# A four-layer sequence kernel on 8 cores: decay product on ScalarE, convolution sums in PSUM, float32 second layer

## The chip, the cores and the metric

One Trainium2 chip, all 8 of its cores in two dies of four; each core computes 4 of the 32 sequences and needs nothing from another. The time of a run is the device time of the slowest core in microseconds (us). In what follows PE is TensorE's matmul, PEld its weight load, DVE VectorE, ACT ScalarE, POOL GpSimd and SP the queue that issues most transfers.

## The reference

x is (32 sequences, 256 steps, 256 features), cond is (32, 256). Four layers, each added to its input (shortened):

```python
# layer 0: recurrence over time, started from cond
h = tanh(x_t @ Wx.T + h @ Wh.T)                       # the step before is added: x = x + hs
# layer 1: spiking units, a = clip(alpha, exp(-1/5), exp(-1/25)), V without its diagonal
u = a * (u - s) + (1 - a) * (x_t @ W.T + s @ V)
s = (u > 1)                                           # x = x + s
# layer 2: two shared units (SiLU) and 8 experts (GELU), the top 2 of them gated
shared = sum_e (silu(x @ s_w1[e].T) * (x @ s_w3[e].T)) @ s_w2[e].T / 2
routed = sum_e gate_e * gelu(x @ r_w1[e].T) @ r_w2[e].T
x = x + (shared + routed) / 4
# layer 3: convolution over 32 time steps with cond as taps, then a linear state
conv = conv_b + sum_k x_pad[:, k:k+L] * cond[k]
state = decay * state + dt * softplus(B) * (x @ Ws)   # B, C = conv @ Wp
x = x + (tanh(C) * state) @ Wo
```

## The kernel before

Features lie on the 128 partitions (two halves, `KD = 2`), tokens (4 per time step) along the free axis. All five engines run one program over slots g = 0 to 315 (`SLOTS`). Slot g holds step g of layer 0's recurrence (`rnn_step`, L546) and step s = g - 10 of the spikes (`spike_step`, L576); these two chains end with slot 266, after which only the parts of layers 2 and 3 are left. The order on each engine is the order in which its loop issues (PE L688, ACT L772, DVE L1002, POOL L1139); only semaphores tie the engines.

One step of the chains: PE sums into `rnn_bank`; ACT takes tanh twice, as float16 high half and exact (L777, L778); DVE makes the low half (L1019), for which PE's next step waits. PE sums the spikes' input into `spike_bank`; DVE subtracts `minus_kept` (L1010, the membrane `u_mem`, which lies in the PSUM bank `dve_bank`), compares (L1013, `spikes`), makes the low half of h, and then multiplies the membrane by `minus_a`, minus the decay (L1024, `minus_kept` for the next step). The order within the slot is thus L1010, L1013, L1019, L1024, then everything else that DVE has in that slot.

Layer 2 runs in 9 chunks of tokens (64, seven of 128, 64), 12 units each: 4 shared ones (256 of the 1024 hidden features) and 8 experts. `moe_order` (L117) writes the parts down: four hidden parts of a shared unit or two of an expert, each followed by the two output parts (`mt` = 0, 1) of the unit four (at the end six) before; `moe_slots` (L136) spreads them evenly over slots, some 1.75 parts a slot, three a slot in the last chunk, which begins at slot 285. A float32 product is made of float16 halves in three passes: high x high, high x low, low x high, so six matmuls a part. The weights are loaded in 14 stages of 1024 columns into 7 buffers (SP, L506) and split in 56 pieces of 256 columns (`pieces_at`, L197; five pieces in four slots, the last in slot 50): ACT makes the high half (L783), DVE (L1044) or, every fourth, POOL (L1174, L1176) the low one. For a shared unit ACT takes tanh of half the first product (L803), DVE makes SiLU (L1053) and multiplies by the second product (L1068) into `hid`; an expert has gelu on ACT (L807) and the gate on POOL (L1190). Then ACT copies `hid` to `hid_hi` (L815, in the slots `HIGH_AT`), DVE subtracts it for `hid_lo` (L1073, in the slots `LOW_AT`), and PE sums the second layer of all units into `y_bank` (`output_part`, L615).

Layer 3's convolution runs on groups of chunks (192, 256, 128, 128, 128 and 192 tokens), 64 tap products each, 32 to a feature half. DVE makes some with a running sum (`tap`, L953 to L976, in the slots of `tap_slots`, L221); ACT makes others (L830) for POOL to add (L1201, in `SUMMED_AT`); 22 of the last group are folded into weights on ACT (L833) for PE (L645). `tap_slots` gives DVE a budget of 700 ns a slot and takes off what it holds the slot to need otherwise: 69 ns + 25/24 ns a column for SiLU, product and `hid_lo`. `free_slots` (L247) does the same for ACT, with `hid_hi` in it. DVE's running sums lie in `dve_bank` behind the membrane, so 256 columns for the first feature half, 248 for the second:

```python
        u_mem = view(dve_bank, B)
        conv_sums = [dve_bank[:, KD * B:KD * B + 2 * P], dve_bank[:, KD * B + 2 * P:]]
...
                total = conv_sums[kd][:, 0:n] if n <= conv_sums[kd].shape[1] else conv[q % 2][:, kd, 0:n]
```

When a group's taps are done POOL adds the two sums (`MERGE_AT`), PE projects them in float32 (`project`, L647, three slots later, `PROJECT_AT`), and ACT copies out four results (L758 to L763). After the last group follow the scan, the output product (`outputs`, L673) and the stores.

Of the kernel before, what the change touches and what calls it, by code (L numbers as in the profile page):

```python
# [23 lines left out]
P = 128  # L24
# [37 lines left out]
SHARED_COLS, ROUTED_COLS = 3 * UNIT_COLS, 2 * UNIT_COLS  # L62
# [7 lines left out]
REST_BEFORE, X_REST_BEFORE = 3, 4  # L70
# [140 lines left out]

def bank_uses():
# [8 lines left out]
def tap_slots():  # L221
# [3 lines left out]
    for q, (a, b) in enumerate(GROUPS):  # L225
        cost = 130 + sum(CHUNK_TOKENS[a:b]) * 25 // 24
        slots.append([])
        for _ in range(GROUP_TAPS[q] if q < LAST_GROUP else OWN_EARLY):
            while room < cost or g <= X3_AT[b - 1 if q < LAST_GROUP else b - 2]:
                g += 1  # L230
                late = sum(336 if n < UNITS * (CHUNKS - 1) else 187 for _, n, _ in moe_at(g)) or 600
                wide = [n for n in units_at(W1_AT, g - 2) + units_at(HIDDEN_AT, g - 2) if n % UNITS < SHARED_UNITS] + units_at(LOW_AT, g)
# [14 lines left out]
def free_slots(first, last, cost, every, n):  # L247

    slots, g = [], first
    while len(slots) < n:  # L250
        copies = sum(CHUNK_TOKENS[u // UNITS] * 2 for u in units_at(W1_AT, g - 1)) + sum(CHUNK_TOKENS[u // UNITS] * 2 + 45 for u in units_at(HIGH_AT, g))
# [37 lines left out]
def build(nc: bass.Bass, x_t: bass.AP, logs_w: bass.AP, small_w: bass.AP, big_w: bass.AP, out_t: bass.AP, gates_dram: bass.AP):  # L289
    with ExitStack() as ctx:  # L290
# [31 lines left out]
        w_split = [sb(f"w_split{j}", [P, BIG_COLS], F16) for j in range(2)]  # L322
        wx_split = [sb(f"wx_split{j}", [P, KD, D], F16) for j in range(2)]
# [15 lines left out]
        u_start, minus_kept = sb("u_start", [P, KD, B]), sb("minus_kept", [P, KD, B])  # L339
# [47 lines left out]
        u_mem = view(dve_bank, B)  # L387
        conv_sums = [dve_bank[:, KD * B:KD * B + 2 * P], dve_bank[:, KD * B + 2 * P:]]
# [8 lines left out]
        stage_hi, stage_lo = sem("stage_hi"), sem("stage_lo")  # L397
# [97 lines left out]
        def _(sp):  # L495
# [30 lines left out]
        def _(pe):  # L526
# [88 lines left out]
            def output_part(n, mt):  # L615
                c, m = divmod(n, UNITS)
                base = unit_at(n) + (2 if m < SHARED_UNITS else 1) * UNIT_COLS
                if mt == 0:
                    weights(c, base + UNIT_COLS)
                    pe.wait_ge(hid_lo_done, n + 1)  # L620
# [5 lines left out]
                last = products(ps_y[:, mt, tokens], [  # L626
                    (w_split[a][:, base + f * D + mt * P:base + f * D + (mt + 1) * P], split[b][:, f, tokens])
                    for f in range(2) for a, b in PASSES], first=m == 0 and mt == 0)
# [142 lines left out]

# [504 lines left out]
```

## Time and profile before

| | |
|---|---|
| median of 3 runs | 388.8 us (388.39 to 388.9) |
| the profiled execution's own time | 388.83 us |
| its span, first to last instruction, on the slowest core | 386.8 us (others from 382.5) |
| busy: PE, PEld | 349.1 us (90%), 332.8 us (86%) |
| busy: DVE, ACT, POOL | 306.2 (79%), 212.7 (55%), 218.5 us (56%) |
| chain that ended last | PE 65%, DVE 22%, issue 5%, DMA 4%, ACT 2% |
| end of the two chains of steps (slot 266) | 331 us |

All rows are of one execution, of the slowest core, with times from the start of its span. A busy share averages over stretches in which different engines are the limit. A matmul's record runs until its result is written, long after the next one may start, so the distance of starts, not the mean duration, is what a row of matmuls costs. The same holds in small on ACT and DVE, where records overlap by about 0.1 us. In the chain that ended last DVE has most of 334 to 348 us, PE nearly all of 348 to 360.

### The profile page before, as it was taken

What the parts mean: (1) busy time and instruction counts of PE and PEld (TensorE: products, weight loads), DVE (VectorE), ACT (ScalarE), POOL (GpSimd) and SP (SyncE); (2) the same over time, 40 slices, a digit from 0 to 9 for tenths busy, and PEclk for the clock granted to TensorE, in tenths of its full rate; (3) what the DMA queues carried; (4) which work ended last, traced back from release to release, by engine and by line L of the source; (5) the groups of instructions that cost most, each with busy time, mean ns of one, the idle gap of its engine ahead of it and who ended that gap; (6) DMA issues with size and microseconds to landing.
All of it is one profiled execution on the core that took longest, in us unless ns stands there. A gap on an engine that the chain in (4) does not pass through costs nothing.

```text
span 386.8 us, 22308 instructions; the slowest of 8 cores (382.5 to 386.8 us)
## 1 busy us (share of the span) xinstructions
PE 349.1 (90%) x8918; PEld 332.8 (86%) x8918; DVE 306.2 (79%) x1778; ACT 212.7 (55%) x993; POOL 218.5 (56%) x409
## 2 busy tenths in 40 slices
PE   0679988999999999999999988899999998979896
PEld 0567877999999999999999888889899996979785
DVE  1568698769556899975578799999788989998884
ACT  4355566534665355456553754556555563775915
POOL 1666647812542276438733686668545664896750
PEclk9999999999999999999999999999999999998999
DMA  4997400001100100020002000020001000110003
GB/s 100 264 318 249 158 5 31 7 3 27 38 4 3 59 4 4 6 59 4 4 3 59 4 3 5 3 59 3 3 5 59 4 4 5 56 31 3 3 2 108
DMA packets 6822, 17.12 MB, mean 44 GB/s; under 512 B 1728, under 2 KB 3008, under 8 KB 6720
## 3 DMA queue, kind: packets, MB, share of 16 engines
q1 hardware_dynamic: 6544, 15.44, 13.4%
q8 instruction: 71, 1.16, 1.3%
q10 hardware_dynamic: 144, 0.27, 0.2%
q14 instruction: 31, 0.25, 0.2%
q0 software_dynamic: 32, 0.00, 0.0%
HBM read 14.62 MB, written 1.08 MB: 41 GB/s over the span
## 4 chain that ended last, share of the span: by engine, by line
PE 65%; DVE 22%; issue 5%; DMA 4%; ACT 2%; SPq 0%; DVEq 0%; ACTq 0%
PE rnn_bank L532 20%; PE hid_bank L532 19%; PE spike_bank L532 14%; PE y_bank L532 13%; DVE dve_bank L976 4%; DVE hid_lo L1073 4%; DMA rows<-big_w 3%; DVE dve_bank L1010 2%; DMA small<-small_w 1%; DVE h_split L1019 1%; DVE w_split L1044 1%; DVE minus_kept L1024 1%; DVE spikes L1013 1%; DVE conv L976 1%; DVE act_g L1053 1%
## 5 line engine op out<-in xcount | busy, mean ns | idle before, releaser
L532 PE MATMUL rnn_bank<-h_split,wh_split 128*128 128x40 f16 (+3 forms) x3060 | 132.0, 182 | 16.3 <-DVE h_split L1019 10.4
L532 PEld LDWEIGHTS rnn_bank<-h_split,wh_split 128*128 128x128 f16 x3060 | 110.1, 98 | 26.1 <-DVE h_split L1019 15.0
L532 PE MATMUL hid_bank<-stream_split,w_split 128*128 128x128 f16 (+1 forms) x1728 | 119.8, 214 | 2.4 <-DVE act_g L1053 2.4
L777 ACT ACTIVATE h_split<-rnn_bank 128x8 f16<-128x8 f32 x255 | 45.1, 177 | 137.1 <-PE rnn_bank L532 135.6
L532 PEld LDWEIGHTS hid_bank<-stream_split,w_split 128*128 128x128 f16 x1728 | 92.7, 98 | 2.7 <-DVE act_g L1053 2.5
L532 PE MATMUL spike_bank<-spikes,v_split 128*128 128x40 f16 (+3 forms) x2040 | 92.0, 180 | 2.6 <-DVE spikes L1013 1.5
L532 PE MATMUL y_bank<-hid_hi,w_split 128*128 128x128 f16 (+1 forms) x864 | 90.6, 214 | 1.6 <-DVE hid_lo L1073 0.8
L1010 DVE TENSOR_TENSOR dve_bank<-spike_bank,minus_kept 128x8 f32<-128x8 f32 x256 | 43.5, 170 | 53.5 <-PE spike_bank L532 51.0
L1190 POOL TENSOR_TENSOR hid<-hid,gates_all 128x256 f32<-128x256 f32 (+1 forms) x72 | 59.6, 830 | 37.1 <-ACT hid L807 22.6
L1201 POOL TENSOR_TENSOR tap_sum<-tap_sum,tap_product 128x128 f32<-128x128 f32 (+2 forms) x114 | 64.8, 580 | 26.4 <-ACT tap_product L830 26.2
L532 PE MATMUL y_bank<-hid_lo,w_split 128*128 128x128 f16 (+1 forms) x432 | 74.5, 214 | 0.0
L532 PEld LDWEIGHTS spike_bank<-spikes,v_split 128*128 128x128 f16 x2040 | 70.6, 97 | 3.8 <-DVE spikes L1013 2.4
L532 PEld LDWEIGHTS y_bank<-hid_hi,w_split 128*128 128x128 f16 x864 | 66.1, 98 | 2.7 <-issue 1.4
L976 DVE SCALAR_TENSOR_TENSOR dve_bank<-stream,small,dve_bank 128x128 f32<-128x128 f32 (+2 forms) x195 | 66.1, 379 | 0.0
L1073 DVE TENSOR_TENSOR hid_lo<-hid,hid_hi 128x256 f16<-128x256 f32 (+1 forms) x108 | 52.4, 486 | 0.8 <-ACT hid_hi L815 0.8
L830 ACT ACTIVATE tap_product<-stream,small 128x128 f32<-128x128 f32 (+2 forms) x114 | 48.4, 434 | 0.1
L815 ACT ACTIVATE hid_hi<-hid 128x256 f16<-128x256 f32 (+1 forms) x108 | 41.9, 390 | 10.1 <-DVE hid L1068 7.5
L778 ACT ACTIVATE rnn_bank<-rnn_bank 128x8 f32<-128x8 f32 x255 | 44.2, 173 | 0.0
L1019 DVE TENSOR_TENSOR h_split<-rnn_bank,h_split 128x8 f16<-128x8 f32 x255 | 39.2, 154 | 6.1 <-ACT rnn_bank L778 6.1
L1024 DVE TENSOR_TENSOR minus_kept<-dve_bank,minus_a 128x8 f32<-128x8 f32 x256 | 41.7, 163 | 0.4
L532 PEld LDWEIGHTS y_bank<-hid_lo,w_split 128*128 128x128 f16 x432 | 41.6, 98 | 0.0
L1013 DVE SCALAR_TENSOR_TENSOR spikes<-spike_bank,minus_kept 128x8 f16<-128x8 f32 x256 | 39.3, 154 | 0.2 <-issue 0.2
(146 smaller groups left out, 437.1 us busy)
## 6 DMA issues: line engine op xcount, KB each, us to landing
rows<-big_w SPq DMA_DIRECT2D x14, 512.0 KB, 10.4
gates_all<-gates_scratch SPq DMA_DIRECT2D x7, 512.0 KB, 4.1
stream<-x_t SPq DMA_DIRECT2D x1, 896.0 KB, 16.5
small<-small_w SPq DMA_DIRECT2D x1, 772.0 KB, 6.1
small<-small_w SPq DMA_DIRECT2D x1, 571.0 KB, 13.1
gates_all<-gates_scratch SPq DMA_DIRECT2D x2, 256.0 KB, 3.3
out_t<-stream SPq DMA_DIRECT2D x2, 256.0 KB, 2.5
small<-small_w SPq DMA_DIRECT2D x1, 384.0 KB, 5.4
```

The source lines that it names most:

```text
L532: last = nc.tensor.matmul(out, w, v, start=first and j == 0, stop=j == len(pairs) - 1, skip_group_check=True)
L777: nc.scalar.activation(h_split[0][:, :, step(g + 1)], at, ACT.Tanh, scale=1.0 / W_SCALE).then_inc(h_hi_done, 1)
L778: nc.scalar.activation(h_exact_of(g + 1), at, ACT.Tanh, scale=1.0 / W_SCALE).then_inc(h_ready, 1)
L830: nc.scalar.activation(to[:, kd, 0:n], stream[:, kd, at:at + n], ACT.Copy, scale=taps[:, kd, k:k + 1]).then_inc(product_done, 1)
L976: ins = nc.vector.scalar_tensor_tensor(out, window, taps[:, kd, k:k + 1], total, ALU.mult, ALU.add)
L1010: nc.vector.tensor_tensor(u_mem, sums, minus_kept[:], ALU.subtract).then_inc(membrane, 1)
L1013: nc.vector.scalar_tensor_tensor(spikes[:, :, step(s)], sums, W_SCALE, minus_kept[:], ALU.subtract, ALU.is_gt).then_inc(spiked, 1)
L1019: nc.vector.tensor_tensor(h_split[1][:, :, step(g + 1)], h_exact_of(g + 1), h_split[0][:, :, step(g + 1)], ALU.subtract).then_inc(h_lo_don ...
L1024: nc.vector.tensor_tensor(minus_kept[:], u_mem, minus_a[:], ALU.mult).then_inc(kept, 1)
L1073: nc.vector.tensor_tensor(hid_lo[n % SPLITS][:, :, tokens], hid[n % HIDS][:, :, tokens], hid_hi[n % SPLITS][:, :, tokens], ALU.subtract).t ...
L1190: nc.gpsimd.tensor_tensor(hid[n % HIDS][:, :, tokens], hid[n % HIDS][:, :, tokens], gate, ALU.mult).then_inc(gated, 1)
L1201: nc.gpsimd.tensor_tensor(to, to, tap_product[a % 2][:, kd, 0:n], ALU.add).then_inc(product_added, 1)
```

## The change

Three edits in one. (1) DVE's product of membrane and decay (L1024) goes to ACT, as two ACTIVATEs with a scale from a pointer (one a feature half), the last that ACT issues in a slot; `minus_kept` gets two buffers and `u_mem` moves to SBUF. (2) `dve_bank` now holds only the convolution's sums, 256 columns for either half. (3) The shared units' second layer is taken in float32: its weights come unsplit by a transfer of their own (1 MB, ahead of stage 5), `hid` is not split, and each output part is two float32 matmuls instead of six float16 ones. What split these weights and this `hid` falls away, 12 stages and 48 pieces are left, and the waits that freed `hid`'s buffers now ask for the sum (`summed`) where the unit is a shared one. The two planners no longer count a shared unit's `hid_lo` and `hid_hi`, so taps and tap products move some slots forward.

```diff
-SHARED_COLS, ROUTED_COLS = 3 * UNIT_COLS, 2 * UNIT_COLS
+SHARED_COLS, ROUTED_COLS = 2 * UNIT_COLS, 2 * UNIT_COLS
-REST_BEFORE, X_REST_BEFORE = 3, 4
+REST_BEFORE, X_REST_BEFORE, LAST_LAYERS_BEFORE = 3, 4, 5
+def halved_at(table, g):
+    return [n for n in units_at(table, g) if n % UNITS >= SHARED_UNITS]
...  tap_slots
-... if n % UNITS < SHARED_UNITS] + units_at(LOW_AT, g)
+... if n % UNITS < SHARED_UNITS] + halved_at(LOW_AT, g)
...  free_slots
-... for u in units_at(HIGH_AT, g))
+... for u in halved_at(HIGH_AT, g))
...  build
+        shared_last = sb("shared_last", [P, SHARED_UNITS * UNIT_COLS])
-        u_start, minus_kept = sb("u_start", [P, KD, B]), sb("minus_kept", [P, KD, B])
+        u_start, u_mem = sb("u_start", [P, KD, B]), sb("u_mem", [P, KD, B])
+        minus_kept = [sb(f"minus_kept{j}", [P, KD, B]) for j in range(2)]
-        u_mem = view(dve_bank, B)
-        conv_sums = [dve_bank[:, KD * B:KD * B + 2 * P], dve_bank[:, KD * B + 2 * P:]]
+        conv_sums = [dve_bank[:, kd * 2 * P:(kd + 1) * 2 * P] for kd in range(KD)]
+        def wait_hid(engine, n):
+            m = n - HIDS
+            if m >= 0 and is_shared(m):
+                engine.wait_ge(summed, m + 1)
+            elif m >= 0:
+                engine.wait_ge(hid_lo_done, routed_before(m) + 1)
...  SP
+                if j == LAST_LAYERS_BEFORE:
+                    sp.dma_start(shared_last[:], last_w).then_inc(last_loaded, 16)
...  PE, output_part
-                    pe.wait_ge(hid_lo_done, n + 1)
+                    if is_shared(n):
+                        if n == 0:
+                            pe.wait_ge(last_loaded, 16)
+                        pe.wait_ge(evacuated, shared_before(n) + 1)
+                    else:
+                        weights(c, base + UNIT_COLS)
+                        pe.wait_ge(hid_lo_done, routed_before(n) + 1)
+                if is_shared(n):
+                    at = m * UNIT_COLS + mt * P
+                    last = products(ps_y[:, mt, tokens], [
+                        (shared_last[:, at + f * D:at + f * D + P], hid[n % HIDS][:, f, tokens]) for f in range(2)], first=m == 0 and mt == 0)
...  ACT, last in the slot
+            def keep(s):
+                act.wait_ge(membrane, s + 1)
+                for k in range(KD):
+                    nc.scalar.activation(minus_kept[(s + 1) % 2][:, k, :], u_mem[:, k, :], ACT.Copy, scale=minus_a[:, k, 0:1]).then_inc(kept, 1)
...
-                for n in units_at(HIGH_AT, g):
-                    if is_shared(n):
-                        act.wait_ge(evacuated, shared_before(n) + 1)
-                    else:
-                        act.wait_ge(gated, routed_before(n) + 1)
+                for n in halved_at(HIGH_AT, g):
+                    act.wait_ge(gated, routed_before(n) + 1)
...
+                if 0 <= s < T - 1:
+                    keep(s)
...  DVE
-                total = conv_sums[kd][:, 0:n] if n <= conv_sums[kd].shape[1] else conv[q % 2][:, kd, 0:n]
+                total = conv_sums[kd][:, 0:n]
-                    dve.wait_ge(kept, s + 1)
+                    dve.wait_ge(kept, 1 + KD * s)
-                    nc.vector.tensor_tensor(u_mem, sums, minus_kept[:], ALU.subtract).then_inc(membrane, 1)
+                    nc.vector.tensor_tensor(u_mem[:], sums, minus_kept[s % 2][:], ALU.subtract).then_inc(membrane, 1)
-                if 0 <= s < T:
-                    dve.wait_ge(spiked, s + 1)
-                    nc.vector.tensor_tensor(minus_kept[:], u_mem, minus_a[:], ALU.mult).then_inc(kept, 1)
-                for n in units_at(LOW_AT, g):
+                for n in halved_at(LOW_AT, g):
```

## Rows read from the trace of the kernel before

**Rows 1.** Busy time by stretch: stretch, its length, then each engine's busy us (instructions).

```profile
50.00:69.00 19.00, 15.44 (x492) 14.06 (x488) 17.50 (x111) 11.71 (x64) 12.59 (x22) 1.00 0.06 19
69.00:208.00 139.00, 137.49 (x3958) 136.34 (x3955) 103.23 (x726) 73.05 (x388) 67.13 (x138) 1.00 0.06 16
208.00:264.00 56.00, 50.36 (x1323) 48.15 (x1321) 52.61 (x267) 31.57 (x144) 36.75 (x62) 1.00 0.09 23
264.00:331.00 67.00, 63.92 (x1648) 60.83 (x1646) 58.67 (x368) 37.37 (x178) 40.35 (x84) 1.00 0.05 16
```

**Rows 2.** Who waited for whom, whole span: total us, times, longest.

```profile
ACT h_split L777 <- PE rnn_bank L532: 135.6, 217, 2.3
...
PEld rnn_bank L532 <- DVE h_split L1019: 15.0, 34, 1.2
```

**Rows 3.** Chain that ended last, two f16 units: start, us; 128, then 64 tokens.

```profile
282.17 0.68 PE y_bank L532 x12
...
357.22 0.35 PE y_bank L532 x12
```

**Rows 4.** float32 on PE: group of loads with mean ns, then the timeline (start, us).

```profile
L532 PEld LDWEIGHTS hid_bank<-conv,small 128*128 128x128 f32 x24 | 3.5, 190 | 0.9 <-DVE conv L976 0.8
...
311.85 0.53 PEld L532 LDWEIGHTS hid_bank<-conv,small 128*128 128x128 f32 x4
311.90 0.66 PE L532 MATMUL hid_bank<-conv,small 128*128 128x128 f32 x4
...
312.50 0.65 PE L532 MATMUL hid_bank<-stream,small 128*64 128x128 f32 x4
...
27.72 0.57 PE L532 MATMUL y_bank<-small 128*128 128x8 f32 x2
28.15 0.56 PE L532 MATMUL rnn_bank<-h_split,wh_split 128*128 128x40 f16 x12
```

**Rows 5.** DVE's groups by form (whole span, taps of 208 to 264 us), then timeline.

```profile
L1073 DVE TENSOR_TENSOR hid_lo<-hid,hid_hi 128x256 f16<-128x256 f32 x84 | 43.5, 518 | 0.0
...
L1024 DVE TENSOR_TENSOR minus_kept<-dve_bank,minus_a 128x8 f32<-128x8 f32 x256 | 41.7, 163 | 0.4
...
L976 DVE SCALAR_TENSOR_TENSOR conv<-stream,small,conv 128x256 f32<-128x256 f32 x18 | 12.6, 701 | 0.0
...
L976 DVE SCALAR_TENSOR_TENSOR dve_bank<-stream,small,dve_bank 128x256 f32<-128x256 f32 x17 | 8.1, 477 | 0.0
...
278.63 0.16 DVE L1019 TENSOR_TENSOR h_split<-rnn_bank,h_split 128x8 f16<-128x8 f32 x1
278.75 0.17 DVE L1024 TENSOR_TENSOR minus_kept<-dve_bank,minus_a 128x8 f32<-128x8 f32 x1
278.83 0.60 DVE L976 SCALAR_TENSOR_TENSOR dve_bank<-stream,small,dve_bank 128x128 f32<-128x128 f32 x2
```

**Rows 6.** ACT's tap products by form, two in a row, and a short slot's timeline.

```profile
L830 ACT ACTIVATE tap_product<-stream,small 128x128 f32<-128x128 f32 x60 | 22.6, 395 | 0.1
...
L830 ACT ACTIVATE tap_product<-stream,small 128x256 f32<-128x256 f32 x24 | 12.2, 508 | 0.0
...
320.60 0.69 ACT L830 ACTIVATE tap_product<-stream,small 128x128 f32<-128x128 f32 x2
...
168.13 0.18 ACT L777 ACTIVATE h_split<-rnn_bank 128x8 f16<-128x8 f32 x1 [0.93 <-PE rnn_bank L532]
...
168.26 0.42 ACT L803 ACTIVATE act_t<-hid_bank 128x256 f32<-128x256 f32 x1
168.56 0.41 ACT L815 ACTIVATE hid_hi<-hid 128x256 f16<-128x256 f32 x1
169.00 0.18 ACT L777 ACTIVATE h_split<-rnn_bank 128x8 f16<-128x8 f32 x1
```

**Rows 7.** The end: DVE's taps in the chain, and PE's last projection in the timeline.

```profile
365.49 4.29 DVE dve_bank L976 x14
...
375.12 0.92 PE L532 MATMUL hid_bank<-conv,small 128*128 128x192 f32 x4 [0.51 <-DVE conv L976]
```

More of the change, by code:

```diff
@@ L231, in tap_slots @@
                 late = sum(336 if n < UNITS * (CHUNKS - 1) else 187 for _, n, _ in moe_at(g)) or 600
-                wide = [n for n in units_at(W1_AT, g - 2) + units_at(HIDDEN_AT, g - 2) if n % UNITS < SHARED_UNITS] + units_at(LOW_AT, g)
+                wide = [n for n in units_at(W1_AT, g - 2) + units_at(HIDDEN_AT, g - 2) if n % UNITS < SHARED_UNITS] + halved_at(LOW_AT, g)
                 busy = sum(69 + 2 * CHUNK_TOKENS[n // UNITS] * 25 // 24 for n in wide)
@@ L250, in free_slots @@
     while len(slots) < n:
-        copies = sum(CHUNK_TOKENS[u // UNITS] * 2 for u in units_at(W1_AT, g - 1)) + sum(CHUNK_TOKENS[u // UNITS] * 2 + 45 for u in units_at(HIGH_AT, g))
+        copies = sum(CHUNK_TOKENS[u // UNITS] * 2 for u in units_at(W1_AT, g - 1)) + sum(CHUNK_TOKENS[u // UNITS] * 2 + 45 for u in halved_at(HIGH_AT, g))
         if copies * 5 // 6 + 50 * (copies > 0) + cost <= ACT_ROOM or g >= last:
@@ L616, in output_part @@
                 c, m = divmod(n, UNITS)
-                base = unit_at(n) + (2 if m < SHARED_UNITS else 1) * UNIT_COLS
+                base = unit_at(n) + UNIT_COLS
                 if mt == 0:
-                    weights(c, base + UNIT_COLS)
-                    pe.wait_ge(hid_lo_done, n + 1)
+                    if is_shared(n):
[5 more added lines that the diff above has]
+                        pe.wait_ge(hid_lo_done, routed_before(n) + 1)
                     if m == 0:
@@ L625, in output_part @@
                 tokens = slice(0, CHUNK_TOKENS[c])
-                last = products(ps_y[:, mt, tokens], [
-                    (w_split[a][:, base + f * D + mt * P:base + f * D + (mt + 1) * P], split[b][:, f, tokens])
-                    for f in range(2) for a, b in PASSES], first=m == 0 and mt == 0)
+                if is_shared(n):
+                    at = m * UNIT_COLS + mt * P
+                    last = products(ps_y[:, mt, tokens], [
+                        (shared_last[:, at + f * D:at + f * D + P], hid[n % HIDS][:, f, tokens]) for f in range(2)], first=m == 0 and mt == 0)
+                else:
+                    last = products(ps_y[:, mt, tokens], [
+                        (w_split[a][:, base + f * D + mt * P:base + f * D + (mt + 1) * P], split[b][:, f, tokens])
+                        for f in range(2) for a, b in PASSES], first=False)
                 if mt == KD - 1:
@@ L1007, in _ @@
                     dve.wait_ge(spike_sums, s + 1)
-                    dve.wait_ge(kept, s + 1)
+                    dve.wait_ge(kept, 1 + KD * s)
                     sums = ps_spike[:, :, B * i:B * (i + 1)]
-                    nc.vector.tensor_tensor(u_mem, sums, minus_kept[:], ALU.subtract).then_inc(membrane, 1)
+                    nc.vector.tensor_tensor(u_mem[:], sums, minus_kept[s % 2][:], ALU.subtract).then_inc(membrane, 1)
                     if g in CHUNK_AT:
                         gate_step(CHUNK_AT.index(g), 0)
-                    nc.vector.scalar_tensor_tensor(spikes[:, :, step(s)], sums, W_SCALE, minus_kept[:], ALU.subtract, ALU.is_gt).then_inc(spiked, 1)
+                    nc.vector.scalar_tensor_tensor(spikes[:, :, step(s)], sums, W_SCALE, minus_kept[s % 2][:], ALU.subtract, ALU.is_gt).then_inc(spiked, 1)
                 elif g in CHUNK_AT:
@@ L1065, in _ @@
                         dve.wait_ge(silu_done, shared_before(n) + 1)
-                        wait(dve, hid_lo_done, n - HIDS + 1)
+                        wait_hid(dve, n)
                         tokens = slice(0, CHUNK_TOKENS[n // UNITS])
-                        nc.vector.scalar_tensor_tensor(hid[n % HIDS][:, :, tokens], act_g[n % 2][:, :, tokens], 0.5 * H_SCALE / (N_SHARED * LAYER * W_SCALE * W_SCALE),
+                        nc.vector.scalar_tensor_tensor(hid[n % HIDS][:, :, tokens], act_g[n % 2][:, :, tokens], 0.5 * H_SCALE / (N_SHARED * LAYER * W_SCALE),
                                                        ps_hid[bank_of(n, 1)][:, :, tokens], ALU.mult, ALU.mult).then_inc(evacuated, 1)
-                for n in units_at(LOW_AT, g):
-                    dve.wait_ge(hid_hi_done, n + 1)
+                for n in halved_at(LOW_AT, g):
+                    dve.wait_ge(hid_hi_done, routed_before(n) + 1)
                     tokens = slice(0, CHUNK_TOKENS[n // UNITS])
@@ L1249 @@
     }
-    units = []
+    units, last_layers = [], []
     for m in range(SHARED_UNITS):
```

16 lines of the change are left out of this document (9 added, 7 removed).

## The prediction

> **What bounds the kernel now.** The page's first part comes first (PE busy 90% of the span, DVE 79%, ACT 55%), but it averages over stretches with different limits. So the view that matters is busy time by stretch [rows 1]. From 69 to 208 us PE lacks 1.5 us of 139 and DVE is at 74%: work added to PE there lengthens the run, and work taken from DVE is worth nothing. From 50 to 69 us (weights are still being split) and from 208 to 264 us (the 256-token taps) it is the other way round: DVE is busy 92 and 94%, PE lacks 3.6 and 5.6 us. From 264 to 331 us PE lacks 3.1 us. The waits tell for whom: PE's weight loads wait 15.0 us for DVE's low half of h, while ACT is the one with room; it waits 135.6 us for PE [rows 2]. PE's lacks are understated, since a 40-column matmul's record is about 0.18 us long though the next may start long before its end; with up to 0.15 us more for each wait I put 50 to 69 us at 5 us and 208 to 264 us at 8. After slot 266 (331 us) no chain is left; DVE carries most of 334 to 348 us, PE 348 to 360, and then DVE's last taps follow the last sum.
>
> **Part 1: float32 second layer, on PE.** Shared unit, one output part (half of D): six f16 matmuls before, two float32 ones after. The f16 price is twelve matmuls in 0.67 to 0.68 us, 0.336 a part, and 0.175 at 64 tokens [rows 3]. A float32 matmul is two records. Four loads of 190 ns mean take 0.53 us, so they start (0.53 - 0.19)/3 = 0.113 us apart [rows 4]: the float32 load sets 0.112 us a record, at 64 tokens as at 128. Entry: the four matmuls behind them take 0.66 us; less some 0.28 for the last that is three steps of 0.13, so the first step is about 0.05 us longer than the others, since a 56 ns matmul hides only half of the load; behind a shorter one I take 0.08. Return to f16: in the projection 0.09 us are lost behind the last record (311.90 to 312.50), but there the weights' width changes from 128 to 64; after the float32 pair at 27.72, whose width stays, the f16 matmul starts at 28.15, 0.43 us for two records, one step each and nothing more (a step is twice as long in that first stretch) [rows 4]. The new parts keep width 128, so I take none. A part alone: 4 x 0.112 + 0.07 - 0.336 = +0.18 us; both parts together 0.894 + 0.07 - 0.67 = +0.29; at 64 tokens +0.35 and +0.62. By the slot formula chunks 1 to 6 have six lone parts and one pair each (1.4 us a chunk, 8.4), chunk 7 eight lone ones (1.5), chunk 0 four and two pairs (2.6), chunk 8 two and three pairs (2.6): +15.1 us. Chunk 7's come at slots 271 to 279, below DVE's stretch from 334 us, which hides them; without that cover they cost 1.5. On the path: **+13.6 us**.
>
> **Part 2: what DVE and ACT lose.** DVE drops 36 of 108 hid_lo, 28 at 518 ns mean, and ACT the 36 hid_hi. DVE drops the product of decay and membrane (256 x 163 ns); from h_split to it 0.12 us pass and from it to the next 0.08, where without it 0.08 would pass in all, so 0.12 us a step, 30 us over the chain [rows 5]. Eight of 56 weight pieces vanish (six of them DVE's, at about the 0.43 us of a hid_lo of the same size, between slots 44 and 50); their megabyte comes by the new transfer ahead of stage 5, so later stages see the same bytes before them and I cost the queue at nothing; if it delayed a stage, ACT's copies and the tanh behind them would wait, up to 3 us. **Part 3:** only the second half's sums of the 256-token group lay outside PSUM: 18 taps of 701 ns become taps like the 17 beside them, 477 ns [rows 5], 4.0 us, all of it within 208 to 264 us.
> So DVE loses in 208 to 264 us 40 x 0.12 + 4.0 + 4 x 0.43 = 10.5 us against 8 us of PE waits. Two of these are the projections, where PE itself works 2 us and ACT copies behind it, and these stay: **-6.0**. In 50 to 69: 16 x 0.12 + 2.5 + 1.0 = 5.4 against 5: **-3.5**. In 22 to 50 the slot is a round trip PE, ACT, DVE, which the product is not part of: **-0.5**. In 69 to 208: **-0.9**. In 264 to 331, about 3 to 4 us of waits, again one projection: **-2.2**. Tail: two shared hid_lo leave DVE's stretch (0.7); by the slot formula 10 instead of 14 early taps of the last group are left after the last sum, 4 x 0.31 us, but PE's 22 folded taps and the projections behind them are ready only 0.5 us before DVE today, so 0.5 counts [rows 7]; the fourth projection comes two slots earlier (0.4): **-1.6**. Together **-14.7 us**. The lower end of this sum is what happens if DVE's gain falls between its lumps, half: -7; the upper end all waits, -19.
>
> **Part 4: the product on ACT.** Two ACTIVATEs of four columns with a pointer scale. The nearest rows are the tap products, with the same pointer: 395 ns at 128 columns and 508 at 256, so 0.88 ns a column; two back to back take 0.69 us, so the second starts 0.29 after the first. Less 124 columns this gives 0.19 us a piece, **0.38 us a step**, and 0.29 us until one is complete [rows 6]. It waits for the membrane (in a full slot about 0.4 us after tanh starts) and stands last in the slot. Behind it in ACT's queue is the next tanh, for which PE's recurrence waits, and DVE's next membrane waits for its result. A slot with two wide ACTIVATEs has ACT taken for 0.13 + 0.60 us; with the product that is 1.11, against 0.87 us in a slot with one part on PE (168.13 to 169.00) [rows 6] and 0.34 more with two. So in the short slots tanh comes up to 0.25 us late, some 35 times of 256; PE then still has 0.2 us of spikes and 0.33 to 0.67 us of units before it needs h. I take **+0.8 us** (nothing to +10). u_mem in SBUF instead of PSUM: nothing, the write is 8 columns.
> The Trainium skill, ScalarE: Activation LUTs, Rules for kernel authors, speaks against this part: it sends a plain mul to VectorE, not to ScalarE. By that rule ACT's 0.38 for DVE's 0.12 us is a bad exchange and the time would be rival B's; by the rows it is paid where ACT idles. The skill's SBUF — State Buffer, Who interferes with whom, has a Vector instruction with two SBUF inputs contend with a GpSimd one that reads SBUF; by it part 3 would also free POOL. The 701 against 477 ns agree on DVE's side; what POOL gains I leave out.
>
> **Sum.** 13.6 - 14.7 + 0.8 = -0.3 us. The profiled execution took 388.83 us (span 386.8 and 2.0 around it), the median of the three runs is 388.8, so both bases agree: **388.5 us**, no change. A measurement of this kernel can tell about 0.2% (0.8 us) from none.
>
> **The rivals.** A, faster: DVE's lumps were the only cause of PE's waits, and nearly all 19 us come back. For it: DVE is busy 94% where PE waits. Against: projections and the first stretch. 13.6 - 19 + 0.8 gives **384.2**. Chance 0.25.
> B, slower: the product on ACT gates the chain. Its place is the run of short slots and the slots behind a projection, where four copies stand ahead of tanh; its price is what tanh is late, 35 x 0.25 = 9 us at the most, and it decides once tanh is later than PE's units last. With 6 us, **394.5**. For it: 1.11 us of work in slots of 0.87. Against: ACT's 135.6 us of waiting [rows 2]. Chance 0.20.
> C, slower: changing from float32 back to f16 costs 0.09 us as in the projection, whatever the width. 56 lone parts and 8 pairs make 64 returns, 56 outside chunk 7's cover: 5.0 us, **393.5**. Chance 0.13.
> The forecast has 0.40, spread evenly over both signs within its own range, 386.5 to 390.5. The remaining 0.02 are something else. Faster: 0.25 + 0.14 = 0.39; within 0.2%: 0.16; slower: 0.12 + 0.20 + 0.13 = 0.45. The range reaches to A and to most of B: 383.5 to 396.
>
> **What would show it.** Part 1: 144 float32 matmuls (288 records) into y_bank, 0.112 us apart, and 69 to 208 us of the old kernel longer by its four to five chunks, about 6 us. Part 2 and 3: the stretch that answers to 208 to 264 us shorter by 4 to 5 us net, no tap at 701 ns, PE's wait for h_split L1019 halved. Part 4: pairs on ACT 0.19 us apart, and PE's waits for ACT's h_split, few now, still under 6 us. The forecast is wrong if PE's waits in the vector-bound stretches stay, if a wait of PE for ACT takes their place, or if a float32 part takes over 0.55 us.

## The result, and the profile after

The changed kernel takes 393.93 us (median of four runs, 392.81 to 394.24) where the old one, run beside it, takes 388.85 us (four runs, 388.39 to 389.19): ratio 1.0126, 95% interval 1.0102 to 1.0150. It is slower by about 5 us. The forecast was 388.5 us, no change; the range 383.5 to 396.0 holds the value. A few executions fall into a slower state of the chip, in which the cores of a die run longer at a lower clock; all medians and ratios here are of the other ones.

The profiled execution took 394.23 us, span 392.4 us on core 4. Its busy time by stretch answers to [rows 1] (same columns):

```profile
50.00:69.00 19.00, 17.79 (x435) 16.90 (x431) 11.07 (x73) 14.07 (x79) 9.93 (x20) 0.82 0.11 18
69.00:208.00 139.00, 138.40 (x3834) 137.55 (x3831) 85.02 (x581) 113.36 (x601) 62.30 (x131) 1.00 0.06 16
208.00:264.00 56.00, 54.87 (x1385) 53.41 (x1382) 45.62 (x238) 47.66 (x235) 36.96 (x66) 1.00 0.08 23
264.00:331.00 67.00, 62.86 (x1583) 60.21 (x1583) 49.70 (x293) 54.27 (x274) 38.01 (x82) 1.00 0.05 12
```

From 208 to 264 us PE now lacks 1.1 us where it lacked 5.6, and DVE is at 81% where it was at 94%. ACT has gone from 31.6 to 47.7 us of 56. So the relief of DVE did what it should in that stretch, and PE is the bound nearly everywhere; only from 264 to 331 us does it lack more than before, 4.1 us against 3.1. The waits of the whole span (us in total, times, longest) say the same, and name a new one:

```profile
ACT h_split L810 <- PE rnn_bank L548: 41.3, 107, 2.1
...
DVE u_mem L1042 <- ACT minus_kept L802: 12.6, 19, 1.9
...
PEld rnn_bank L548 <- ACT h_split L810: 7.9, 21, 1.5
PEld rnn_bank L548 <- DVE h_split L1051: 5.9, 17, 0.9
PE rnn_bank L548 <- ACT h_split L810: 4.9, 13, 1.3
```

The wait of the weight loads for DVE's low half fell from 15.0 to 5.9 us, and ACT's waiting for PE from 135.6 to 41.3 us [rows 2]. The new line is DVE's next membrane waiting for ACT's product, up to 1.9 us at a time. ACT now waits less for PE because its product, 122.9 us of instructions, fills that time.

PE's timeline of three parts (a pair, then a lone one) shows what float32 costs (start, us):

```profile
217.34 0.35 PE L548 MATMUL spike_bank<-spikes,v_split 128*128 128x40 f16 x8
217.55 1.14 PE L548 MATMUL y_bank<-hid,shared_last 128*128 128x128 f32 x8
218.52 0.46 PE L548 MATMUL rnn_bank<-h_split,wh_split 128*128 128x40 f16 x12
...
220.00 0.35 PE L548 MATMUL spike_bank<-spikes,v_split 128*128 128x40 f16 x8
220.19 0.69 PE L548 MATMUL y_bank<-hid,shared_last 128*128 128x128 f32 x4
220.72 0.56 PE L548 MATMUL rnn_bank<-h_split,wh_split 128*128 128x40 f16 x12
```

From start to start a lone part takes 0.53 us and a pair 0.97, where f16 took 0.336 and 0.67. Over all slots from 70 to 206 us that hold the same matmuls (core 3 before, core 2 after), a slot with one lone part went from 0.835 to 1.031 us (medians), one with a hidden part beside it from 1.172 to 1.367, one with a pair from 1.172 to 1.480: +0.196 and +0.308 us.

The groups by form:

```profile
L802 ACT ACTIVATE minus_kept<-u_mem,minus_a 128x4 f32<-128x4 f32 x510 | 122.9, 292 | 17.3 <-DVE u_mem L1042 15.2
...
L548 PE MATMUL y_bank<-hid,shared_last 128*128 128x128 f32 x224 | 35.9, 290 | 0.0
...
L1008 DVE SCALAR_TENSOR_TENSOR dve_bank<-stream,small,dve_bank 128x256 f32<-128x256 f32 x34 | 15.4, 477 | 0.0
L548 PE MATMUL y_bank<-hid,shared_last 128*128 128x64 f32 x64 | 10.4, 307 | 0.3 <-DVE stream L1111 0.3
```

288 float32 records, and no tap of 701 ns is left [rows 5].

To see where the time went, each kernel is cut at its own steps instead of at fixed times: DVE's membrane instruction of step 0, 58, 160, 208 and 255, then the start of the last matmul of the units' second layer, then the end. Each number is the median over the eight cores of one profiled execution, in us; the 20 us before step 0 are left out, and medians of stretches do not add up exactly to the median of the spans (384.7 and 390.2 us).

```
                 0-58   58-160  160-208  208-255  to last unit   rest
before           65.8   119.8    67.8     55.9      32.5         21.8
changed          66.2   122.4    65.6     56.7      37.0         22.0
```

So 160 to 208, the stretch of the 256-token taps, won 2.2 us. Steps 58 to 160 lost 2.6, and the part behind the recurrence, from the last membrane to the last unit, lost 4.5: nearly as much as the whole result.

### The profile page after: what moved, and what is told of

The parts are those of the page before. It is cut to its first block, busy times and chain, and to the rows that moved or that the text cites. A ratio compares the mean times of both kernels' runs of the same rounds, so it can differ in the third digit from the quotient of the medians.

```text
span 392.4 us, 22142 instructions; the slowest of 8 cores (389.2 to 392.4 us)
## 1 busy us (share of the span) xinstructions
PE 362.0 (92%) x8774; PEld 347.4 (89%) x8774; DVE 264.8 (67%) x1480; ACT 298.6 (76%) x1459; POOL 209.0 (53%) x405
## 4 chain that ended last, share of the span: by engine, by line
PE 76%; ACT 8%; DVE 7%; issue 5%; POOL 2%; DMA 1%; DVEq 0%; ACTq 0%; POOLq 0%
PE rnn_bank L548 23%; PE hid_bank L548 21%; PE y_bank L548 17%; PE spike_bank L548 15%; ACT minus_kept L802 2%; DMA logs<-logs_w 1%; DVE w_split L1073 1%; DVE u_mem L1042 1%; ACT h_split L810 1%; DVE dve_bank L1008 1%; POOL tap_sum L1230 1%; POOL hid L1219 1%; ACT tap_product L860 1%; ACT w_split L816 1%; DVE h_split L1051 1%
## 5 line engine op out<-in xcount | busy, mean ns | idle before, releaser
L802 ACT ACTIVATE minus_kept<-u_mem,minus_a 128x4 f32<-128x4 f32 x510 | 122.9, 292 | 17.3 <-DVE u_mem L1042 15.2
L1042 DVE TENSOR_TENSOR u_mem<-spike_bank,minus_kept 128x8 f32<-128x8 f32 x256 | 42.0, 164 | 98.0 <-PE spike_bank L548 82.2
L1219 POOL TENSOR_TENSOR hid<-hid,gates_all 128x256 f32<-128x256 f32 (+1 forms) x72 | 57.2, 795 | 58.3 <-ACT hid L840 45.4
L810 ACT ACTIVATE h_split<-rnn_bank 128x8 f16<-128x8 f32 x255 | 45.1, 177 | 43.6 <-PE rnn_bank L548 41.3
L1008 DVE SCALAR_TENSOR_TENSOR dve_bank<-stream,small,dve_bank 128x128 f32<-128x128 f32 (+2 forms) x212 | 72.7, 386 | 0.0
L548 PE MATMUL y_bank<-hid_hi,w_split 128*128 128x128 f16 (+1 forms) x576 | 59.5, 214 | 0.6 <-DVE hid_lo L1102 0.6
L548 PE MATMUL y_bank<-hid_lo,w_split 128*128 128x128 f16 (+1 forms) x288 | 49.5, 214 | 0.0
L548 PE MATMUL y_bank<-hid,shared_last 128*128 128x128 f32 (+1 forms) x288 | 46.2, 294 | 0.3 <-DVE stream L1111 0.3
L548 PEld LDWEIGHTS y_bank<-hid_hi,w_split 128*128 128x128 f16 x576 | 43.9, 98 | 1.0 <-DVE hid_lo L1102 0.9
L1102 DVE TENSOR_TENSOR hid_lo<-hid,hid_hi 128x256 f16<-128x256 f32 (+1 forms) x72 | 38.2, 531 | 4.9 <-ACT hid_hi L845 4.8
L548 PEld LDWEIGHTS y_bank<-hid,shared_last 128*128 128x128 f32 x288 | 37.7, 197 | 0.5 <-issue 0.5
## 6 DMA issues: line engine op xcount, KB each, us to landing
stream<-x_t SPq DMA_DIRECT2D x1, 896.0 KB, 15.1
```

The source lines that it names most:

```text
L548: last = nc.tensor.matmul(out, w, v, start=first and j == 0, stop=j == len(pairs) - 1, skip_group_check=True)
L802: nc.scalar.activation(minus_kept[(s + 1) % 2][:, k, :], u_mem[:, k, :], ACT.Copy, scale=minus_a[:, k, 0:1]).then_inc(kept, 1)
L810: nc.scalar.activation(h_split[0][:, :, step(g + 1)], at, ACT.Tanh, scale=1.0 / W_SCALE).then_inc(h_hi_done, 1)
L1008: ins = nc.vector.scalar_tensor_tensor(out, window, taps[:, kd, k:k + 1], total, ALU.mult, ALU.add)
L1042: nc.vector.tensor_tensor(u_mem[:], sums, minus_kept[s % 2][:], ALU.subtract).then_inc(membrane, 1)
L1102: nc.vector.tensor_tensor(hid_lo[n % SPLITS][:, :, tokens], hid[n % HIDS][:, :, tokens], hid_hi[n % SPLITS][:, :, tokens], ALU.subtract).t ...
```

## The experiments

All are timed in five rounds against the old kernel on the same chip. Its median was 388.86, 388.88, 389.06 and 388.69 us in the four sets, so times of different sets can be compared to some 0.3 us; the intervals of the ratios are 0.0020 to 0.0036 (0.8 to 1.4 us) wide to each side, so a difference of two variants under 1.3 to 2 us is not clear of them.

**The parts, one by one.** First the changed kernel with float32 undone: the code of the second layer, its transfer, the planner's tables are those of before; the product stays on ACT, the sums in PSUM.

```diff
-                if is_shared(n):
-                    last = products(ps_y[:, mt, tokens], [(shared_last[...], hid[n % HIDS][:, f, tokens]) for f in range(2)], ...)
+                last = products(ps_y[:, mt, tokens], [(w_split[a][...], split[b][:, f, tokens]) for f in range(2) for a, b in PASSES], ...)
```

> The changed kernel with its float32 part undone: the second layer of the shared units is split in f16 again (planner, transfer and weight pieces as before the change), the product stays on ACT and all running sums in PSUM. Theory P (PE pays for float32, and nearly all 15 us of it land on the path, the two chunks behind the recurrence included, while the relief of DVE brings back less than half): about 384 to 386 us, 8 to 10 below the changed kernel and 3 to 5 below the old one. Rival K (the product on ACT holds up the chain and is what the change pays for): 391 us or more, at most 3 below the changed kernel, and slower than the old one.

Measured: 383.84 us, ratio 0.9867 (0.9845 to 0.9888). Float32 costs 10.1 us beside the two other parts, and those two together bring 5.0 us. Theory P holds, and rival K, that the product on ACT is what the change pays for, falls.

The changed kernel with the product back on DVE:

```diff
-                if 0 <= s < T - 1:
-                    keep(s)
...
+                if 0 <= s < T:
+                    dve.wait_ge(spiked, s + 1)
+                    nc.vector.tensor_tensor(minus_kept[:], u_mem[:], minus_a[:], ALU.mult).then_inc(kept, 1)
```

> The changed kernel with the product of decay and membrane back on DVE: float32 second layer and all sums in PSUM stay. Theory P: 394 to 396 us, nothing or up to 2 us slower than the changed kernel, since DVE gets 30 us of work back and only a part of its slots are full. Rival K: 388 to 390 us, 4 to 6 us faster than the changed kernel, with PE's waits for ACT gone.

Measured: 400.06 us, ratio 1.0300 (1.0278 to 1.0323), 6.1 us over the changed kernel. That is more than either theory gave. Float32 alone on the old kernel gave too much as well:

```diff
-        u_mem = view(dve_bank, B)
+        u_mem = sb("u_mem", [P, KD, B])
...
+                    at = m * UNIT_COLS + mt * P
+                    last = products(ps_y[:, mt, tokens], [(shared_last[...], hid[n % HIDS][:, f, tokens]) for f in range(2)], ...)
```

> The old kernel with the float32 part alone (unsplit second layer of the shared units, its transfer, its planner tables); product on DVE, sums as before. Theory P: 15 us of matmuls less 3 to 5 us of relief: 398 to 400 us, 10 us over the old kernel. Rival K: 389 to 391 us, since float32 pays for itself in relief of DVE.

Measured: 402.88 us, ratio 1.0359 (1.0333 to 1.0385). The expectation left out that in this kernel the membrane had moved to SBUF too. And the sums in PSUM, which free no work but shorten 18 taps, made the old kernel slower:

```diff
-        u_mem = view(dve_bank, B)
-        conv_sums = [dve_bank[:, KD * B:KD * B + 2 * P], dve_bank[:, KD * B + 2 * P:]]
+        conv_sums = [dve_bank[:, kd * 2 * P:(kd + 1) * 2 * P] for kd in range(KD)]
```

> The old kernel with all running sums of the 256-token group in PSUM and the membrane in SBUF, nothing else. The 18 taps of 701 ns become 477 ns, 4.0 us less on DVE between 208 and 264 us. Theory P with DVE bound there: 3 to 4 us faster, 385 to 386 us. Rival (DVE's gain falls between its lumps, or POOL was waiting anyway): within 1 us of 388.8.

Measured: 394.82 us, ratio 1.0149 (1.0125 to 1.0173), a miss on both sides. The three kernels with a surprise have one thing in common: the membrane is in SBUF while the product is on DVE. Hence a new theory, S, and a kernel with this move alone:

```diff
-        u_mem = view(dve_bank, B)
+        u_mem = sb("u_mem", [P, KD, B])
```

> The old kernel with the membrane in SBUF instead of PSUM and nothing else: the product on DVE then reads two SBUF tensors. Theory S (that product is what made the run with all sums in PSUM slower: 162 ns before, 346 ns there between 208 and 264 us, while POOL works): the product again above 300 ns in the stretches where POOL is busy, and 396 to 399 us, that is the 394.8 of that run plus up to 4 us of slow taps. Rival T (the taps in PSUM did it, by another order of DVE's work): product at 163 ns and 388 to 389.5 us.

Measured: 400.37 us, ratio 1.0278 (1.0242 to 1.0313), a little over the range of theory S and far from rival T. Eight columns in another memory cost 11.5 us. The group of the product between 208 and 264 us, and the timeline at one step (us, duration):

```profile
L1024 DVE TENSOR_TENSOR minus_kept<-u_mem,minus_a 128x8 f32<-128x8 f32 x37 | 11.6, 314 | 0.0
```

```profile
223.97 0.85 POOL L1190 TENSOR_TENSOR hid<-hid,gates_all 128x256 f32<-128x256 f32 x1
224.05 0.79 DVE L1024 TENSOR_TENSOR minus_kept<-u_mem,minus_a 128x8 f32<-128x8 f32 x1
```

The product that took 163 ns from PSUM [rows 5] takes 314 ns on average there, and this one 0.79 us: it begins 0.08 us after POOL's instruction and ends at 224.84, 0.02 after it. Of the products of that execution (core 5) that begin while POOL computes (91, its small row instructions not counted), the mean is 414 ns and the longest 847. 57 of them take over 250 ns, and every one of these ends 0.02 to 0.03 us after the POOL instruction in which it began; of the 78 with POOL idle around them the median is 167 ns. In the old kernel, with the same POOL work, 103 such products take 164 ns on average. Theory S is shown. The Trainium skill, SBUF — State Buffer, Who interferes with whom, has a Vector instruction with two SBUF inputs contend with a GpSimd one that reads SBUF; the trace agrees, with 414 against 164 ns. The taps' gain stands when the two kernels that share the move are compared: 394.82 against 400.37, 5.6 us. (Without that move it is smaller, 2.4 and 2.9 us below.)

So the clean single parts are these. The product alone on ACT, where only ACT reads the membrane:

```diff
+            def keep(s):
+                act.wait_ge(membrane, s + 1)
+                for k in range(KD):
+                    nc.scalar.activation(minus_kept[(s + 1) % 2][:, k, :], u_mem[:, k, :], ACT.Copy, scale=minus_a[:, k, 0:1]).then_inc(kept, 1)
```

> The old kernel with the product on ACT (membrane in SBUF, read by ACT alone) and nothing else; sums and f16 split as before. Theory P: of the 5.1 us that product and sums bring together, the sums' 18 taps are 4.0 us of DVE, of which 2 to 3 land; the product alone 386 to 387 us, 2 to 3 faster than the old kernel. Rival K (ACT gates): 389 us or more.

Measured: 386.26 us, ratio 0.9928 (0.9903 to 0.9952): 2.6 us faster, as theory P had it; the sums in PSUM bring 2.4 us on top (383.84). The changed kernel without them:

```diff
-                total = conv_sums[kd][:, 0:n]
+                total = conv_sums[kd][:, 0:n] if n <= conv_sums[kd].shape[1] else conv[q % 2][:, kd, 0:n]
```

> The changed kernel with the second half's sums of the 256-token group back in SBUF (18 taps of about 700 ns). Theory P: DVE has room again once the product and the low halves are gone, so of the 4.0 us at most 2 land: 394.5 to 396 us. Rival (DVE still bounds 208 to 264 us): 398 us.

Measured: 396.80 us, ratio 1.0200 (1.0167 to 1.0232), 2.9 us over the changed kernel, between the theories and beyond what I allowed. Float32 alone, membrane left in PSUM:

```diff
         u_mem = view(dve_bank, B)
+                    last = products(ps_y[:, mt, tokens], [(shared_last[...], hid[n % HIDS][:, f, tokens]) for f in range(2)], ...)
```

> The old kernel with the float32 part alone, now with the membrane left in PSUM, so that DVE's product stays at 163 ns. Theory P (float32 is paid in full on PE and brings back little): the 10.1 and 10.5 us that it costs beside a product on ACT, less up to 3 us of relief that DVE can use here: 396 to 399 us. Rival R (with DVE full, its own relief pays for it): 389 to 391 us.

Measured: 395.30 us, ratio 1.0169 (1.0144 to 1.0195), just under the range of theory P: +6.2 us alone (its old kernel took 389.06), against +10.5 beside the product on ACT (386.26 to 396.80). So the low halves that it takes from DVE bring some 4 us more while DVE has the product too than once the product is gone. The reliefs compete for the same waits: the product on ACT gains 2.6 us in the old kernel, and on top of float32 it gains nothing (395.30 to 396.80, a difference within the intervals).

**What the product on ACT costs.** The changed kernel without the product anywhere:

```diff
-                if 0 <= s < T - 1:
-                    keep(s)
...
-                    dve.wait_ge(kept, 1 + KD * s)
+                    dve.wait_ge(kept, 1)
```

> The changed kernel without the product of decay and membrane on any engine: every step uses the first step's value, so this part of the computation is left out. It bounds what the product on ACT costs. Theory P: 392.5 to 394 us, under 1.5 us faster than the changed kernel. Rival K: 388 to 390 us, 4 us or more faster.

Measured: 390.56 us, ratio 1.0046 (1.0026 to 1.0066): 3.4 us faster than the changed kernel, over theory P's bound and short of rival K's. By steps it gains 0.9, 0.1, 1.4 and 1.5 us in the four stretches of the recurrence and 0.2 behind it. Of the first 0.9 about half is the clock and not the product: three cores of the changed kernel's execution have a lower clock there and none of this one's (last section), and against the five others the gain is 0.4. One place where the product holds up the steps, in the changed kernel:

```profile
306.48 0.36 ACT L789 ACTIVATE rows<-hid_bank,small 64x128 f32<-64x128 f32 x1
306.87 0.48 ACT L802 ACTIVATE minus_kept<-u_mem,minus_a 128x4 f32<-128x4 f32 x2
307.38 0.18 ACT L810 ACTIVATE h_split<-rnn_bank 128x8 f16<-128x8 f32 x1
...
307.46 0.17 DVE L1042 TENSOR_TENSOR u_mem<-spike_bank,minus_kept 128x8 f32<-128x8 f32 x1 [1.31 <-ACT minus_kept L802]
...
307.62 0.54 PE L548 MATMUL rnn_bank<-h_split,wh_split 128*128 128x40 f16 x12 [0.69 <-ACT h_split L810]
```

The product stands behind the four projection copies; DVE's next membrane waits 1.31 us for it, and tanh, behind it in ACT's queue, makes PE wait 0.69. Is it the place, then? The product ahead of the tap products, folds and copies, in the changed kernel:

```diff
+                if 0 <= s < T - 1:
+                    keep(s)
                 for q in range(len(GROUPS)):
                     for j in units_at(SUMMED_AT[q], g):
...
-                if 0 <= s < T - 1:
-                    keep(s)
```

> The changed kernel, float32 part and all, with ACT's product moved ahead of its tap products, folds and projection copies in the slot. Leaving the product out altogether brought 3.3 us. Theory W (most of that is the wait behind the wide copies, since DVE's next membrane waits for the product): 391.5 to 392.5 us. Rival L (ACT's 0.48 us a step is too much work wherever it stands, and the tap products then come later): 393 to 394.5 us.

Measured: 392.98 us, ratio 1.0117 (1.0090 to 1.0143). 0.95 us faster, within what the two intervals leave open: it falls on the rival's edge, and short of theory W. By the medians the place is under a third of the 3.4 us. The waits tell part of the rest. Those of PE's weight loads for ACT's h_split between 210 and 330 us on core 2, in the changed kernel, then without the product, then with it early:

```profile
PEld rnn_bank L548 <- ACT h_split L810: 2.8, 3, 1.5
...
PEld rnn_bank L548 <- ACT h_split L810: 1.3, 2, 1.0
...
PEld rnn_bank L548 <- ACT h_split L810: 2.7, 3, 1.3
```

From step 0 to step 255 (medians of the eight cores) they are 4.5, 2.6 and 4.4 us, of 14.9, 11.9 and 14.1 us that the weight loads wait in all, while DVE's waits for the product are 12.4 us, none and 9.1. So up to 1.9 of the 3.4 us is ACT's tanh coming late, and moving the product ahead of the wide instructions leaves that as it is. What carries the remaining 1.5 us stays open.

**What bounds the stretch behind the recurrence.** It grew in every pair of kernels with and without float32, whatever else was changed: 32.5 to 37.1 us with it alone, 32.5 to 37.1 beside the product on ACT, 33.3 to 37.0 beside product and sums (medians of the cores; the fastest core goes from 31.8 to 36.2 in all three). In the changed kernel the chain of waits runs there through POOL:

```profile
345.97 0.69 POOL tap_sum L1230 x2
...
349.31 1.05 POOL hid L1219
350.83 0.62 DVE hid_lo L1102
351.97 0.82 PE hid_bank L548 x12
```

Two kernels tell the engines apart. POOL's additions of the fifth group cut to 8 columns:

```diff
+                            n = 8 if q == 4 else n
                             to = tap_sum[q % 2][:, kd, 0:n]
```

> The changed kernel, with POOL's additions of the fifth group's tap products (slots 271 on) cut to 8 columns, so most of that sum is left out; ACT's products stay. Theory Q (behind the recurrence POOL is what the routed units wait for, in both kernels): from the last membrane to the last unit's second layer 34 to 35 us instead of 37, the kernel 2 to 3 us faster, 391 to 392 us. Rival D (DVE is): nothing, 393 to 394.5 us.

Measured: 391.79 us, ratio 1.0069 (1.0047 to 1.0091), and 34.4 instead of 37.0 us from the last membrane to the last unit. The additions behind the recurrence, in the changed kernel and here:

```profile
L1230 POOL TENSOR_TENSOR tap_sum<-tap_sum,tap_product 128x128 f32<-128x128 f32 x20 | 9.8, 511 | 1.1 <-ACT tap_product L860 0.8
```

```profile
L1231 POOL TENSOR_TENSOR tap_sum<-tap_sum,tap_product 128x8 f32<-128x8 f32 x20 | 4.8, 252 | 4.0 <-ACT tap_product L860 3.7
```

5.0 us less of POOL's work shortens the stretch by 2.6. DVE's taps of the same group, cut in the same way, which takes 4.7 us from DVE's work behind the recurrence (38 taps in 6.5 us for 11.2):

```diff
+                if q == 4 and 0 < i < GROUP_TAPS[q] - KD:
+                    n = 8
+                    total = out = total[:, 0:n]
                 window = stream[:, kd, at:at + n]
```

> The changed kernel, with DVE's taps of the fifth group cut to 8 columns except the first and the last of each half, so most of that sum is left out. Theory Q: from the last membrane to the last unit's second layer still 36 to 37 us, the kernel within 1 us of the changed one. Rival D: 34 to 35 us there, and 391 to 392 us in all.

Measured: 393.27 us, ratio 1.0117 (1.0086 to 1.0147), 37.0 us in the stretch, as in the changed kernel. Theory Q holds for the changed kernel: behind the recurrence POOL is waited for, and DVE's taps are not. On the old kernel neither cut was run.

**A version that beats both.** Product on ACT and all sums in PSUM without float32 is 383.84 us. With the product early in the slot (the edit shown above, on that version):

> The version without float32 (383.8 us: product on ACT, all sums in PSUM, f16 split), with ACT's product moved ahead of its tap products, folds and projection copies in the slot. Theory P (what the product on ACT costs, some 3 us, is DVE's next membrane waiting for it behind the wide copies): 382 to 383 us, with DVE's waits for the product halved. Rival (ACT is as full as before and the wide copies then come later): 383.5 to 385 us.

Measured: 382.96 us, ratio 0.9847 (0.9821 to 0.9873). The gain over 383.84 lies within the intervals. DVE's waits for the product between 50 and 325 us only fell from 18.7 to 15.8 us, though the longest halved (1.7 to 0.9). Last, denser taps on DVE:

```diff
-SLOT_ROOM, LATE_ROOM, ACT_ROOM = 700, 1.0, 700
+SLOT_ROOM, LATE_ROOM, ACT_ROOM = 820, 1.0, 700
```

> The version without float32 and with the early product (383.0 us), with the planner's room for DVE's taps raised from 700 to 820 ns a slot, as the product has left DVE: the taps of the first four groups end 3 to 10 slots earlier (125, 194, 219, 251 instead of 132, 204, 225, 254), the projections stay where ACT's and POOL's taps put them. If DVE's lumps still hold up the chain, 383 to 385 us (denser taps, nothing gained at the end); if taps at the end of a group do, 382 us. I take no change, 382.5 to 383.5.

Measured: 384.03 us, ratio 0.9878 (0.9855 to 0.9901), 1.1 us more than without. Taps that end earlier bring nothing; by the plan the projections stay where ACT's and POOL's taps put them, but that this is the reason was not tested. Product and sums without float32, with the product early, is the best version run: 1.5% faster than the old kernel and 2.8% faster than the changed one.

## Why the prediction was wrong

**What bounds the kernel** was read rightly for the recurrence: PE between 69 and 208 us, DVE before and after.

**Part 1, the price of float32.** +0.196 us a lone part (forecast 0.18), +0.308 a pair (0.29). The count of parts was right for chunks 1 to 6 (8.9 us with these prices) and chunk 0 (2.6 as forecast), but not behind the recurrence: without steps between them a unit's two parts stand back to back on PE even where they belong to two slots, so that chunks 7 and 8 have four pairs each.

```profile
341.58 1.11 PE L548 MATMUL y_bank<-hid,shared_last 128*128 128x128 f32 x8
342.53 0.83 PE L548 MATMUL hid_bank<-stream_split,w_split 128*128 128x128 f16 x12
...
361.10 1.08 PE L548 MATMUL y_bank<-hid,shared_last 128*128 128x64 f32 x8
362.02 0.51 PE L548 MATMUL hid_bank<-stream_split,w_split 128*128 128x64 f16 x12
```

A pair of chunk 7 takes 0.94 to 1.00 us against 0.67 in float16, one of chunk 8 0.92 against 0.35 [rows 3]: +1.2 us and +2.3, where the forecast has 1.5 and 2.6. The sum is then 15.0 us, close to the forecast's 15.1. Rival C, 0.09 us for each return to f16, is refuted: entry and return together fit into the 0.196. (Its 56 lone parts and 8 pairs are not the 50 and 11 that part 1 counts; by these it would have had 4.8 us, not 5.0.)

**One step that failed** is the cover of chunk 7 ("below DVE's stretch from 334 us, which hides them"). It is not hidden. I took DVE, full from 342 to 348 us, for the bound there; POOL was just as full in the old kernel (10.0 of the 10 us from 340 to 350, DVE 9.9), and in the changed kernel cutting DVE's taps moved nothing. If DVE's stretch hid chunk 7, PE's waits behind it would be 1.2 us shorter now. PE's waits there before hidden parts, in the old kernel and then in the changed one, are not:

```profile
PE hid_bank L532 <- DVE act_g L1053: 2.4, 1, 2.4
...
PE hid_bank L548 <- DVE act_g L1082: 1.6, 1, 1.6
PE hid_bank L548 <- ACT hid L840: 1.3, 1, 1.3
```

So the 1.2 us come on top. That they do because float32 delays the hidden parts that feed POOL's routed units is the likely reading, with POOL what is waited for, but it was not tested by itself. The stretch grew by 4.3 to 4.5 us where float32's own price in it is 3.5; the further 0.8 to 1.0 us stays open.

**Parts 2 and 3, the relief of DVE.** The kernel without any product bounds it: 388.85 + 15.0 - 390.56 leaves 13.3 us of relief, a remainder, against the 14.7 forecast. Its places were partly wrong. By steps, with each chunk's price added back, it is 3.1 us in the first stretch (forecast 4.0), 1.9 from 58 to 160 (0.9), 8.8 from 160 to 255 (8.2), and behind the recurrence nothing, or a loss of 0.8 (1.6 forecast, the same failed reading). Among the 13.3 are the sums in PSUM at 2.4 to 2.9 us of their 4.0. The forecast left out what POOL would gain from them; its additions of 256 columns take 737 ns in the changed kernel and 772 with the sums back in SBUF, 0.8 us over 24 of them.

**Part 4, the product on ACT**, is the step that failed by most. The work was right: 0.48 us for two, the second 0.19 behind the first, 0.38 us a step. What it does to the chain I put at 0.8 us; leaving it out brings 3.4 (the difference of two medians, each uncertain by 0.9, and perhaps 0.5 of it the clock). I counted the late tanh of short slots and trusted PE's spikes and units to cover it; late tanh shows as 1.9 us more of waiting weight loads. The second way, DVE's next membrane waiting for the product, is named in the prediction and has no price there; the trace has 12.6 us of it in 19 waits, but moving the product ahead cut such waits by 3.3 us and the time by 0.95, so only a part of them reaches the path. "Nothing to +10" held the value.

**The sum**, redone: 15.0 - 13.3 + 3.4 = +5.1 us, in which the 13.3 is what was left over. Against -0.3 that is 1.4 from part 1 (nearly all of it chunk 7's cover), 1.4 from the relief and 2.6 from part 4.

**Rival B** (394.5 us) came nearest in time, but its mechanism gives at most 3.4 of the 6 us it had, and the result needs chunk 7 and the smaller relief for the rest. The rule of the Trainium skill that went with it (ScalarE: Activation LUTs, Rules for kernel authors: a plain mul on VectorE) is not borne out in the old kernel, where the move of the product gains 2.6 us; beside float32 it gains nothing. Rival A's full recovery did not come: the relief was 13 of its 19 us. Of what would show each step, the 288 records, the vanished 701 ns taps, the wait for h_split more than halved and PE's waits for ACT's h_split at 4.9 us all came as written (the weight loads' waits for it are 7.9 us). The last of these signs misled: in the old kernel it was 4.3 us, 3.3 of them before step 0, so a limit of 6 us over the whole span could not show part 4 going wrong. The stretch of the 256-token taps got 2.2 us shorter where 4 to 5 were forecast, for two chunks of float32 (3.0 us) fall within it. And 69 to 208 us of the old kernel were to grow by about 6 us for four to five chunks; steps 58 to 160 hold three (4.4 us) and grew by 2.6.

## What to carry to other kernels

Price a change at the stretch behind the last recurrence as carefully as in the steady part: an engine that is busy all of a stretch is not its bound if another one is as full, and cutting a few columns of each engine's work there tells which is. When work leaves a busy engine in several ways at once, their gains compete for the same waits: the product's move was worth 2.6 us alone and nothing beside float32. And where an operand is moved to make room for another, look at what else reads it: the move from PSUM to SBUF cost 11.5 us with DVE as the reader, while the kernel in which ACT alone reads it is 2.6 us faster than the old one.

## What the runs showed of the hardware

DVE's 8-column product with both inputs in SBUF, begun while POOL computes, took 414 ns on average and up to 847, where with one input in PSUM it took 164 ns in the same place. I had expected nothing of it, as the write is small; what counts is POOL's instruction that it waits out: 57 of 57 long ones end 0.02 to 0.03 us behind it.

An ACTIVATE of four columns with a pointer scale takes 292 ns, and the next one starts 0.19 us after its start.

The granted clock also moved. In the profiled execution of the changed kernel three of the eight cores (0, 4 and 5) have one of 0.72 between 50 and 62 us, and core 4 has 0.82 from 50 to 69 us, where that of the old kernel has 1.00 on all cores from 22 to 69 us. The mean clock and the spans of two of them:

```profile
core 3: 389.4 us, clock 1.000
core 4: 392.4 us, clock 0.987
```

Cores 4 and 5 take 68.0 and 67.8 us for the first 58 steps and core 0 66.5, against 65.6 to 66.4 on the five cores at full clock, so up to 2.4 us of a core's span come with the lower of the two clock levels (1.2 against 2.4 GHz) in part of that stretch. It does not make the result: the spans of those five have a median of 390.1 us, against 384.7 over the eight of the old kernel. Nor does it belong to one of the three edits: one to five cores have such a stretch before 69 us in twelve of the variants, with the product on ACT and on DVE, none in two (the changed kernel with the product on DVE, and without it), and in other executions of the old kernel the mean clock of a core goes down to 0.985. What sets it off was not tried.
